# Cross attention in a 12-block perceiver kernel: fewer places of weighting per half, and two results moved to the scores' PSUM banks

### What does this kernel compute?

```python
x = x + xattn(layernorm(x), ctx, ctx, ...)   # layers 0 to 3
# in each:
q = (x @ Wq + bq).reshape(b, l, H, D).transpose(0, 2, 1, 3)
k = (context @ Wk + bk).reshape(b, s, H, D).transpose(0, 2, 1, 3)
v = (context @ Wv + bv).reshape(b, s, H, D).transpose(0, 2, 1, 3)
attn = softmax(einsum('bhld,bhsd->bhls', q, k) * scale (+ mask))
out = einsum('bhls,bhsd->bhld', attn, v)
x = x + out.transpose(0, 2, 1, 3).reshape(b, l, E) @ Wp + bp
```

### What was edited?

Where the weightings are done now depends on the mask. Without a mask, all seven groups of a half are weighted in step 0 of the next iteration, and `prob_t` is a ring of 8. With the additive mask, groups 0 and 1 stay in step 2 and the other five go to step 0 of the next iteration, with a ring of 6. With the fill mask the places and the ring stay. In all layers, T of step 5 goes to banks 0 and 1, and V of step 5 (n = 2 and 5) goes to bank 2, except for batch entry 0.

```diff
-WEIGHTED_AT = {2: (0, 1), 4: (2, 3)}
+WEIGHTED_AT = {None: ({}, 8), 'add': ({2: (0, 1)}, 6), 'fill': ({2: (0, 1), 4: (2, 3)}, 4)}
...
+    weighted_at, RING = WEIGHTED_AT[mask]
+    weighted_late = [x for x in range(STEPS) if x not in sum(weighted_at.values(), ())]
...
-    prob_t = st.tile("prob_t", [P, 4, 2, 512])
+    prob_t = st.tile("prob_t", [P, RING, 2, 512])
...
     def value_bank(b, n):
         if n == 6:
             return TURNED + 1
+        if n in (2, 5) and b:
+            return 2
         return (TURNED, UNIT, TURNED + 1)[n % 3] if b == 0 else UNIT
 
     def turn_bank(u, i):
 
-        return 0 if u == LAST and i % 2 else TURNED
+        return 0 if i == 5 or u == LAST and i % 2 else TURNED
...
     def ring(u, i):
-        return (u * STEPS + i) % 4
+        return (u * STEPS + i) % RING
...
             if attend:
-                for x in WEIGHTED_AT.get(i, ()):
+                for x in weighted_at.get(i, ()):
                     weighted(u, x)
             if u >= 1 and i == 0:
-                for x in (4, 5, 6):
+                for x in weighted_late:
                     weighted(u - 1, x)
-        for x in (4, 5, 6):
+        for x in weighted_late:
             weighted(LAST, x)
...
         engine.wait_ge(*st.at('t_mm', n + 1))
-        if n >= 4:
-            engine.wait_ge(*st.at('pv_mm', n - 3))
+        if n >= RING:
+            engine.wait_ge(*st.at('pv_mm', n - RING + 1))
```

### Where does the old version spend its time?

One profiled execution on the slowest core, in us unless ns is written; L12 is line 12 of the kernel. 1 busy time (PEld: TensorE's weight loads), 2 busy tenths in 40 slices (PEclk: granted clock), 3 DMA queues, 4 the chain that ended last, 5 costly groups with the idle time before them and its releaser, 6 DMA issues. The chain is left out here.

```text
span 4095.6 us, 100177 instructions
## 1 busy us (share of the span) xinstructions
PE 3753.1 (92%) x42032; PEld 3162.9 (77%) x42032; DVE 2759.3 (67%) x7205; ACT 2150.3 (53%) x2963; POOL 1459.2 (36%) x1261
## 2 busy tenths in 40 slices
PE   7999999875999999988999999985997999999857
PEld 6888888634888888757788888864996888888646
DVE  5777777665777777753777777755446777777544
ACT  4565555454655656533455555533654565565434
POOL 3333333101322222130655555403773322222146
PEclk9999999987999999989999999987998999999978
DMA  3122123001111111010211121002542111110035
GB/s 97 50 66 58 50 66 111 25 16 40 42 38 38 42 38 34 18 32 23 77 52 57 50 66 54 30 13 89 196 149 75 38 34 42 42 34 26 13 111 175
DMA packets 125584, 235.80 MB, mean 58 GB/s; under 512 B 9920, under 2 KB 114768, under 8 KB 121296
## 3 DMA queue, kind: packets, MB, share of 16 engines
q1 hardware_dynamic: 118032, 175.58, 14.5%
q0 software_dynamic: 7104, 53.81, 3.8%
HBM read 208.39 MB, written 20.97 MB: 56 GB/s over the span
## 5 line engine op out<-in xcount | busy, mean ns | idle before, releaser
L598 ACT COPY prob_t<-ps 128x1024 f32<-128x1024 f32 x512 | 518.4, 1013 | 1104.5 <-PE ps L486 1104.5
L486 PE MATMUL ps<-c_ident,prob 128*128 128x128 f32 (+1 forms) x6656 | 915.4, 279 | 12.7 <-ACT prob L736 9.9
L486 PEld LDWEIGHTS ps<-c_ident,prob 128*128 128x128 f32 (+1 forms) x6656 | 716.5, 141 | 188.7 <-issue 157.3
L736 ACT ACTIVATE prob<-prob,nmx 128x1601 f32<-128x1601 f32 x512 | 828.7, 1625 | 1.1 <-DVE nmx L649 1.1
L502 PE MATMUL ps<-ctx,wk 128*128 128x400 f32 (+1 forms) x3072 | 692.2, 361 | 21.5 <-DVE vals L608 14.0
L516 PE MATMUL ps<-wv,ctx 128*128 128x256 f32 x4992 | 703.9, 289 | 3.2 <-DVE vals L608 3.1
L516 PEld LDWEIGHTS ps<-wv,ctx 128*128 128x128 f32 x4992 | 619.4, 186 | 10.4 <-DVE vals L608 4.0
L640 DVE CUSTOM_DVE_ANT_0 prob<-ps,mk 128x400 f32<-128x400 f32 (+2 forms) x1024 | 526.7, 570 | 107.9 <-PE ps L474 102.8
L643 DVE TENSOR_SCALAR_CACHE_REDUCE prob<-ps 128x400 f32<-128x400 f32 (+2 forms) x1024 | 526.8, 571 | 92.8 <-PE ps L474 88.7
L502 PEld LDWEIGHTS ps<-ctx,wk 128*128 128x128 f32 x3072 | 535.1, 191 | 45.0 <-DVE vals L608 28.4
L598 DVE COPY prob_t<-ps 128x1024 f32<-128x1024 f32 (+1 forms) x384 | 402.4, 1048 | 246.1 <-PE ps L486 245.7
(11 more groups left out here) (352 smaller groups left out, 4233.6 us busy)
## 6 DMA issues: line engine op xcount, KB each, us to landing
raw_ctx<-in_ctx_t SPq DMA_DIRECT2D x120, 400.0 KB, 3.3
raw_ctx<-in_ctx_t SPq DMA_DIRECT2D x60, 402.0 KB, 5.1
raw_ctx<-in_ctx_t SPq DMA_DIRECT2D x60, 399.0 KB, 3.2
mk<-in_mask_f SPq DMA_DIRECT2D x32, 400.2 KB, 5.5
mk<-in_mask_i SPq DMA_DIRECT2D x16, 800.5 KB, 4.4
sorted<-zeros SPq DMA_DIRECT2D x2, 3840.0 KB, 19.9
rows<-sorted SPq DMA_DIRECT2D x30, 256.0 KB, 3.4
done<-done SPq DMA_DIRECT2D x30, 256.0 KB, 2.4
```

Source lines behind the costliest of these rows:

```text
L486: mm = pe.transpose(ps[0:w, turn_bank(u, i) + a, r * P:(r + 1) * P], prob[u % 2][:, r, x * P:x * P + w], cst['ident'][:])
L598: copy(prob_t[0:w, ring(u, i), 0:nb, :], ps[0:w, turn_bank(u, i):turn_bank(u, i) + nb, :]).then_inc(st[sem], 1)
L736: a.activation(prob[h % 2][:, r, :], prob[h % 2][:, r, :], ACT.Exp, bias=nmx[:, r:r + 1], accum_out=den[h % 2][:, r:r + 1]).then_inc(st['e ...
```

### What were the times without the change?

| | |
|---|---|
| median of 3 runs | 4090.07 us (4085.83 to 4095.25) |
| the profiled execution | 4096.9 us |
| its span, first to last instruction | 4095.6 us |
| mean granted TensorE clock | 0.951 |
| PE busy, weight loads busy | 3753.1 us, 3162.9 us |
| DVE, ACT, POOL busy | 2759.3 us, 2150.3 us, 1459.2 us |

### What was expected?

PE bounds the four cross attentions, busy 99.5% between layer ends. The terms 39.6 + 13.8 + 28.4 - 17.4 - 9.0 - 2.4 make 53.0 us less, for a median of 4037 us; range 4020 to 4064.

### Did it help?

Faster: a run takes 1.0% less time than it did.

The changed kernel takes 4048.31 us (median of 4 runs, 4046.57 to 4049.97) against 4088.03 us for the kernel before (4 runs). The ratio is 0.990 with a 95% interval of 0.9883 to 0.9917: 40 us faster, where the prediction had 53 us less and a range of 4020 to 4064 us. The mean granted clock is 0.953 (0.951 before), and inside the cross attention of layer 1 it is 1.00 as before: the rival of a falling clock is out.

What follows compares the result with a forecast made beforehand.

Steps and rivals of the forecast that it cites:

- the rival of a falling clock: Clock drops to 1.2 GHz at the new wait in 45 even halves, costing 63.9 us: 4101 us, chance 3%.
- the moves: Moved weighting: 39.6 us gained in layers 1 and 3, 13.8 in layer 0, less 17.4, 9.0 and 2.4 given back.
- K's wait for V's copy: Step 6's keys wait for DVE's copy of step 5's values; new banks remove 0.48 us in 60 even halves, 28.4 us.
- Step 4's place: Weighting between keys and turning goes, layers 0, 1, 3: 1.28 us less, 0.82 back at step 0, 0.46 gained a half.
- Step 2's place: Weighting between keys and scores goes, layers 1 and 3: 1.02 us less, 0.82 back at step 0, 0.20 gained a half.
- What is late next: First turning after even halves waits for exponentials: 0.58 us in layers 1 and 3 (17.4 us), 0.60 in layer 0 (9.0).
- The ends of the layers: The last half gets half 30's early weightings exposed: 0.8 us in three layers, 2.4 us; bounds 0 and 1.64 a layer.
- The lengths of the halves: Layer 1: even half from 22.11 to 21.55 us, odd from 22.32 to 21.66; layer 2's odd halves unchanged.
- the group of 104 loads: Step 0's weighting grows from 40 loads to 104, 2.9 us with the gap behind it; more would show the forecast wrong.
- the late DVE: Step 0's scores or the keys wait for DVE's chain in steps 5 and 6, giving back 27 us: 4064 us, chance 12%.
- The gaps are not what PE loses: Matmuls run on over gaps at shape changes, so only 26.0 us less and no new wait: 4064 us, chance 7%.
- No wait at T: Exponentials start earlier, so the first turning of a half doesn't wait and 26.4 us stay gained: 4011 us, chance 8%.

Runs made afterwards that it cites:

- The run with one place more: Against the kernel with only the banks changed, group 4 also weighted in step 5 in layers 0, 1 and 3: 4073.07 us, ratio 0.996 to before.
- The two-place kernel: Against the changed kernel, layers 1 and 3 keep groups 0 and 1 weighted in step 2, ring of 6: 4046.7 us, ratio 0.9892 to before.
- the four kernels: Changed kernel 4048.31 us, only banks changed 4046.87; with step 0's keys before its turning and a free bank: weighting moved 4023.73, at three old places 4043.38.

### Why was the prediction right, and where its terms were off?

The time lay in the range, the sign was right, and the gain was 40 us in place of 53. What the parts give is another matter. The forecast gave the banks 28.4 us and the moves 39.6 + 13.8 - 17.4 - 9.0 - 2.4 = 24.6; the runs give the banks 41.3 and the moves -1.4. That the total came out so near is in part luck: the errors have opposite signs. Term by term, with the sum made from the changed kernel's rows and the runs:

- **K's wait for V's copy: 28.4 us, right, but not all.** The layout for step 5 kept "T(6) 2.41 later as now (1317.75 to 1320.16)". In those 2.41 us lay the wait of T(6) for bank 4, 0.11 to 0.13 us in each of 120 halves. The banks alone are worth 15 pairs x 0.74 x 4 = 44 us by layer 2's trace and 41.3 us by the run (4088.21 - 4046.87): 13 to 16 us more than forecast.
- **Step 4's place: 0.46 us was mis-sized.** Two parts were off. The 32 moved loads cost 0.88 us and not 0.82 (the price came from a difference of two rounded times), and 0.12 us of the gap is no loss, since T behind equal-shaped work takes that much longer anyway. Trace: 1.17 less 0.88, 0.27 to 0.29 us. The run with one place more gives 0.29. Over 90 halves 24 to 26 us in place of 41.4 (39.6 + 13.8 less step 2's 12.0).
- **Step 2's place: 0.20 us was mis-sized, and is 0.04.** The same 0.06 us, and 0.10 us of S; 0.92 us went and 0.88 came back. The two-place kernel measures no difference. Over 60 halves 2 us in place of 12.
- **What is late next: right in mechanism, and nearly so in size.** 0.58 us was forecast for layers 1 and 3, 0.59 is in the trace, 26.6 us in 45 halves where the term had 26.4, and 21 us by the four kernels. It came out so near because two errors cancel on PE's way to that T: 0.11 us less went in step 4 (1.17 in place of 1.28) and 0.13 us more behind it, T(6)'s wait. In layer 0, where 0.60 was forecast, it is 0.59 too. No such wait was expected behind odd halves, and none is there.
- **The ends of the layers: 2.4 us, too little.** From S of half 30 to the next stage's first turning, before and after: layer 0 38.50 and 39.64 us, layer 1 38.82 and 40.97, layer 3 38.51 and 41.01, layer 2 39.03 and 38.11. Together 4.9 us longer. Against the kernel with only the banks (38.51, 38.52 and 38.52 in layers 0, 1 and 3) the moves cost 1.1, 2.5 and 2.5 us, 6.1 in all, which is above the forecast's upper bound of 1.64 us in two of the three layers. The starts of layers 1 and 3, for which the forecast had no term of their own, gained 1.8 and 2.2 us against the same kernel (41.30 and 41.37 to 39.51 and 39.21). No run took the starts apart.

With these sizes, step 2, step 4, banks, wait and ends in this order: 2 + 25 + 44 - 27 - 5 = 39 us, and 40 were measured. Two errors of opposite sign (16 us too little for the banks, 26 too much for the places) and 2.5 us at the ends make up the 13 us between 53 and 40. The sum leaves the starts out, and each of its terms is good to a few us at best.

Of the signs that the prediction named for being right, the 224 gaps, K's wait for values gone and T's 45 waits of 0.59 us are there. The lengths of the halves are not the forecast ones, as shown above. Of its signs for being wrong one is met by a little: with the gap behind it the group of 104 loads takes 2.98 us (1283.98 to 1286.96), where the forecast had 2.9. The loads alone are busy for 2.78.

Of the rivals, the late DVE didn't come in the changed kernel: S, K and T wait for no copy in its steady halves. "The gaps are not what PE loses" is half right: of 0.46 us of gaps at a place some 0.28 are lost. No wait at T was wrong, and so was the falling clock. The Trainium skill, TensorEngine Tiling (Array Packing), section Key Properties, states that a change of tiling mode drains TensorE, and these traces agree with it as far as they have pauses of 0.20 to 0.27 us at most changes of shape. Counting these pauses in the row of weight loads overstates a place's price by 0.17 us here (0.46 against 0.29).

### What carries over to other kernels?

When PE is the bound, price a removal by start-to-start times of the whole stretch in the new neighbourhood, not by the gaps that the profile lists: the work behind a gap may run on into it. When laying out the new order from old rows, look at each interval kept "as now" for a wait inside it. And after removing PE's time, ask which chain that PE doesn't drive ends last at the next join: here the wait for four exponentials took back what the moves gave, and only issuing work that doesn't need them in front of that join (with a bank that was free) made the moves worth 20 us.

### What did the runs show of the hardware?

- A gap of 0.20 us (behind W) or 0.26 us (behind S) in the weight loads stood in front of T at a change of tile shape, and T then took 0.82 to 0.83 us to the next start; with no change ahead it took 0.93 to 0.95. Not all of the gap is time lost. Between V and W, also a change of shape, the list showed no gap (V 1.63 us to the next start, its loads 1.49).
- Small weightings in a row had one marginal price at the four lengths that occur: 32 loads 0.81 us, 40 1.03, 72 1.91 (layer 0), 104 2.78, which is 0.027 to 0.0275 us a load between them.
- Waits of 0.59 us in 45 halves left the granted clock of the layer at 1.00.
